# Stacked query and key copies in interleaved partitions, and paced row loads

### What does this kernel compute?

```python
def bitnet_linear(x, weight, scale_param):
    s = jnp.maximum(jnp.mean(jnp.abs(weight), axis=1), 1e-08)
    binary_w = jnp.sign(weight / s[:, None])
    y = jnp.einsum('bsi,oi->bso', x, binary_w)
    y = y * (s * scale_param)[None, None, :]
    return jnp.nan_to_num(y, nan=0.0, posinf=1000000.0, neginf=-1000000.0)
q = bitnet_linear(hidden_states, q_weight, q_scale)     # 32 heads of 32
k = bitnet_linear(hidden_states, k_weight, k_scale)     # 8 heads of 32, each for 4 query heads
v = bitnet_linear(hidden_states, v_weight, v_scale)
scores = jnp.einsum('bhqd,bhkd->bhqk', q, k) / np.sqrt(HEAD_DIM)
attn = jax.nn.softmax(scores, axis=-1)
out = jnp.einsum('bhqk,bhkd->bhqd', attn, v)
out = out.transpose(0, 2, 1, 3).reshape(b, s, HIDDEN)
return bitnet_linear(out, o_weight, o_scale)
```

### Which lines change?

The three copies of channel d go to partitions 3d, 3d+1 and 3d+2 of the stack, not to d, 32+d and 64+d. Row loads of the later groups, of the context and of seven of the output weight blocks wait until the last stack transfers issued ahead of them have landed. The four diagonals of a row step are made by one VectorE multiply with broadcasts and go through one matmul of 512 columns; the multiply is a step of its own (`diag_v`, `diag_o`), and the row steps of o move from behind the first group into its heads 51 to 62.

```diff
-    order += signs(VB + 1) + flip_sign(VB) + with_inside(q_parts(0, 0), 4, flip_sign(VB + 1))
+    order += signs(VB + 1) + flip_sign(VB) + [("diag_v",)] + with_inside(q_parts(0, 0), 4, flip_sign(VB + 1))
...
+            for i, at in ((0, 51), (1, 60)):
+                put(at, ("diag_o", i))
+                put(at + 1, ("row_o", i))
+                put(at + 2, ("row_o_out", i))
...
-        if g == 0:
-            order += [("row_o", 0), ("row_o_out", 0), ("row_o", 1), ("row_o_out", 1)]
...
+AFTER_STACK = ({("load", "x", g, m) for g in range(1, NG) for m in range(TILES)}
+               | {("load", "c", 0, m) for m in range(TILES)}
+               | {("wload", OB + i) for i in range(1, KB)})
...
# TensorE, row_v and row_o
-                for i in range(n):
-                    d = diag_first[which, at[0]] + i
-                    e.wait_ge(sem["diag"], d + 1)
-                    t = pe.matmul(J[:, i * P:(i + 1) * P], ones[:, :], tmp[d % 2][:, 0:P], start=True, stop=True)
-                    t.then_inc(full, 1) if i == n - 1 else t.then_inc(sem["row_set"], 1)
+                e.wait_ge(sem["diag"], number + 1)
+                pe.matmul(J[:, 0:n * P], ones[:, :], tmp[number % 2][:, 0:n * P], start=True, stop=True).then_inc(full, 1)
...
# VectorE, now in the steps diag_v and diag_o
-                    if which == "o" and i < 2:
-                        _, full, use = bank_of("row_o_out" if at[0] else "row_v_out", 0)
-                        e.wait_ge(full, use + 1)
-                    elif which == "o":
-                        e.wait_ge(sem["row_set"], 1 + 3 * at[0] + i - 1)
-                    dve.tensor_scalar(tmp[d % 2][:, 0:P], ident[:, :], chan[:, idx:idx + 1], None,
-                                      ALU.mult).then_inc(sem["diag"], 1)
+                if number > 1:
+                    _, full, use = bank_of("row_v_out", 0)
+                    e.wait_ge(full, use + 1)
+                dve.tensor_tensor(
+                    tmp[number % 2][:, 0:n * P].rearrange("p (i n) -> p i n", i=n),
+                    ident[:, :].rearrange("p (o n) -> p o n", o=1).to_broadcast([P, n, P]),
+                    chan[:, first:first + n].rearrange("p (i o) -> p i o", o=1).to_broadcast([P, n, P]),
+                    ALU.mult).then_inc(sem["diag"], 1)
...
# sync queue, ahead of a row load
+                if step in AFTER_STACK:
+                    e.wait_ge(stacked[stack % 2], 48 * (stack // 2 + 1))
...
# sync queue, k_out and q_out
-                        sp.dma_start(kst[a * HD:(a + 1) * HD, kt * (P // HD):(kt + 1) * (P // HD), :].bitcast(F32),
+                        sp.dma_start(kst[a:SUB:3, kt * (P // HD):(kt + 1) * (P // HD), :].bitcast(F32),
...
-                        sp.dma_start(qst[U % Q_STACKS][a * HD:(a + 1) * HD, :, :].bitcast(F32),
+                        sp.dma_start(qst[U % Q_STACKS][a:SUB:3, :, :].bitcast(F32),
```

More of the change, by code:

```diff
@@ L546, in build_program @@
     z_banks = bank[4:6]
-    names = ("consts scale_landed scale_mixed scale_cols abs chan mean_dve sign sign_set diag row_set "
+    names = ("consts scale_landed scale_mixed scale_cols abs chan mean_dve sign sign_set diag "
              "row_copied ln_stat ln_pow ln_done y_applied split_hi split_lo stack_hi stack_lo v_set "
@@ L709, in build_program @@
     row_numbers = {("v", 0): 0, ("o", 0): 1, ("o", 1): 2}
-    diag_first = {("v", 0): 0, ("o", 0): KT, ("o", 1): KT + 4}
     def tensor_program(e):
@@ L749, in tensor_program @@
                 n = min(4, ROW_FIRST[which][1])
+                number = row_numbers[which, at[0]]
                 e.wait_ge(sem["consts"], 4)
                 bank_free(e, kind + "_out", *at)
-                for i in range(n):
-                    d = diag_first[which, at[0]] + i
-                    e.wait_ge(sem["diag"], d + 1)
-                    t = pe.matmul(J[:, i * P:(i + 1) * P], ones[:, :], tmp[d % 2][:, 0:P], start=True, stop=True)
-                    t.then_inc(full, 1) if i == n - 1 else t.then_inc(sem["row_set"], 1)
+                e.wait_ge(sem["diag"], number + 1)
+                pe.matmul(J[:, 0:n * P], ones[:, :], tmp[number % 2][:, 0:n * P], start=True, stop=True).then_inc(full, 1)
             elif kind == "k":
@@ L1296, in vector_program @@
                     sem["y_applied"], 1)
-            elif kind in ("row_v", "row_o"):
+            elif kind in ("diag_v", "diag_o"):
                 which = kind[-1]
+                part = at[0] if at else 0
                 first, n = ROW_FIRST[which]
-                for i in range(min(4, n)):
-                    idx = first + 4 * at[0] + i
-                    d = diag_first[which, at[0]] + i
+                n = min(4, n)
+                first += 4 * part
+                number = row_numbers[which, part]
+                for idx in range(first, first + n):
                     e.wait_ge(sem["chan"], SIGN["sign", idx] + 1)
-                    e.wait_ge(sem["consts"], 3)
-                    if which == "o" and i < 2:
-                        _, full, use = bank_of("row_o_out" if at[0] else "row_v_out", 0)
-                        e.wait_ge(full, use + 1)
-                    elif which == "o":
-                        e.wait_ge(sem["row_set"], 1 + 3 * at[0] + i - 1)
-                    dve.tensor_scalar(tmp[d % 2][:, 0:P], ident[:, :], chan[:, idx:idx + 1], None,
-                                      ALU.mult).then_inc(sem["diag"], 1)
+                e.wait_ge(sem["consts"], 3)
+                if number > 1:
[6 more added lines that the diff above has]
+                    ALU.mult).then_inc(sem["diag"], 1)
             elif kind in ("row_v_out", "row_o_out"):
@@ L1622, in sync_program @@
         sp = e.eng
-        reload = []
+        reload, stack = [], None
         for kind, *at in ORDER:
@@ L1658, in sync_program @@
                 g, kt = at
-                s = STACK[(kind, *at)]
+                s = stack = STACK[(kind, *at)]
                 b = hl[s % 2]
```

### Where does the old version spend its time?

The page is one execution under the profiler, slowest core; times in us unless marked ns, Lnnn a source line. Parts: engine busy times, 40 slices in busy tenths (PEclk is TensorE's granted clock), DMA queues, the critical chain, the costliest instruction groups (busy, mean ns, idle before and its releaser), DMA issues.

```text
span 1485.5 us, 22620 instructions
## 1 busy us (share of the span) xinstructions
PE 1361.7 (92%) x8423; PEld 969.2 (65%) x8423; DVE 908.5 (61%) x1615; ACT 709.9 (48%) x1589; POOL 516.5 (35%) x457
## 2 busy tenths in 40 slices
PE   6788899899989998898889798778999999999998
PEld 4555455545555555557667676667888887887886
DVE  5578556835683668667486584663754754763645
ACT  4376503540354145437567475664544354354352
POOL 2047503760476156602121121123432432342230
PEclk9999899999999999999999999999999999999999
DMA  5786645665548455365546364436300310310121
GB/s 150 143 167 130 117 78 123 94 96 107 111 76 121 108 111 114 102 194 151 153 102 171 92 169 111 129 100 232 136 10 15 116 41 1 114 57 1 71 71 57
DMA packets 94881, 157.55 MB, mean 106 GB/s; under 512 B 9910, under 2 KB 49076, under 8 KB 94772
## 3 DMA queue, kind: packets, MB, share of 16 engines
q1 hardware_dynamic: 94772, 156.11, 44.1%
HBM read 82.15 MB, written 25.17 MB: 72 GB/s over the span
## 4 chain that ended last, share of the span: by engine, by line
PE 65%; DVE 12%; DMA 10%; ACT 5%; issue 5%; SPq 2%; POOL 1%; DVEq 0%; POOLq 0%; ACTq 0%
PE bank L1002 16%; PE bank L1014 8%; PE bank L918 7%; DMA q_stack<-hi_lo 5%; PE bank L790 5%; PE bank L903 3%; PE bank L744 3%; PE bank L824 3%; PE bank L839 2%; PE bank L804 2%; PE bank L1027 2%; PE bank L876 2%; PE bank L987 2%; PE bank L888 2%; PE bank L765 2%
## 5 line engine op out<-in xcount | busy, mean ns | idle before, releaser
L1556 POOL TENSOR_TENSOR fold<-wide 128x512 f32<-128x512 f32 x128 | 164.1, 1291 | 240.5 <-ACT wide L1082 221.3
L1082 ACT ACTIVATE wide<-bank 128x512 f32<-128x512 f32 x256 | 151.3, 597 | 141.7 <-PE bank L824 139.5
L1617 POOL TENSOR_TENSOR v_lo<-v_all,v_hi 128x512 fp32r<-128x512 f32 x88 | 122.7, 1395 | 233.6 <-ACT v_hi L1189 233.6
L1364 DVE TENSOR_REDUCE neg_top<-bank 128x2 f32<-128x512 f32 x256 | 171.0, 681 | 52.9 <-PE bank L804 51.5
L824 PE MATMUL bank<-q_stack,k_stack 98*128 98x512 f32 x256 | 138.4, 541 | 3.4 <-ACT wide L1082 2.6
L1002 PE MATMUL bank<-pT_hi,v_hi 128*128 128x512 f32 x352 | 137.3, 390 | 1.2 <-POOL v_lo L1617 1.2
L1002 PE MATMUL bank<-pT_hi,v_lo 128*128 128x512 f32 x352 | 137.2, 390 | 0.0
L1002 PE MATMUL bank<-pT_lo,v_hi 128*128 128x512 f32 x352 | 136.9, 389 | 0.0
L1513 DVE SCALAR_TENSOR_TENSOR inner<-bank,b_cols,inner 128x512 f32<-128x512 f32 x88 | 65.9, 749 | 111.3 <-PE bank L1002 108.0
L804 PE MATMUL bank<-k_stack,q_stack 96*128 96x256 f32 x512 | 111.0, 304 | 15.4 <-DMA q_stack<-hi_lo 9.7
L1099 ACT ACTIVATE wide<-bank,neg_max 128x256 f32<-128x256 f32 x256 | 120.0, 488 | 7.3 <-DVE neg_max L1392 7.3
(11 more groups left out here) (178 smaller groups left out, 3114.5 us busy)
## 6 DMA issues: line engine op xcount, KB each, us to landing
q_stack<-hi_lo SPq DMA_DIRECT2D x96, 256.0 KB, 6.4
xin<-x_scratch SPq DMA_DIRECT2D x32, 512.0 KB, 4.6
xq_stack<-xhi_lo SPq DMA_DIRECT2D x128, 128.0 KB, 2.4
x_res<-in_x SPq DMA_DIRECT2D x21, 512.0 KB, 5.0
x_scratch<-x_res SPq DMA_DIRECT2D x16, 512.0 KB, 2.9
xin<-in_ctx SPq DMA_DIRECT2D x16, 512.0 KB, 4.7
x_res<-x_scratch SPq DMA_DIRECT2D x16, 512.0 KB, 4.2
x_group<-x_scratch SPq DMA_DIRECT2D x32, 256.0 KB, 3.3
```

Of the source, the lines that this page charges most:

```text
L1082: act.activation(PT[m % PT_RING][:, :], tiles[m % 2][:, :], ACT.Exp).then_inc(sem["tile_exped"], 1)
L1364: dve.tensor_reduce(neg_top[U % 2][:, r, b, :], tops[n % 2][:, :].rearrange("p (a b) -> p a b", a=QT), AX.X, ALU.max, negate=True).then_in ...
L1556: pool.tensor_tensor(fold[f % FOLD_RING][:, :], PT[2 * f % PT_RING][:, :], PT[(2 * f + 1) % PT_RING][:, :], ALU.add).then_inc(sem["folded" ...
L1617: pool.tensor_tensor(lo[:, :, :, 0:n], inner_gu(f, n), hi[:, :, :, 0:n].bitcast(F32), ALU.subtract).then_inc(sem["iw_lo"], 1)
```

### How long did it take before?

| | before |
|---|---|
| median of 3 runs | 1490.9 us |
| profiled execution, its own time | 1487.32 us |
| its span | 1485.5 us |
| TensorE busy | 1361.7 us (92%) |
| VectorE / ScalarE / GpSimd busy | 61% / 48% / 35% |
| DMA q_stack<-hi_lo in the chain that ended last | 5% |
| mean DMA rate | 106 GB/s |

### What was expected?

The prediction took TensorE, busy 92% of the span, to bound the kernel, so only its real waits give time back. Stacks 6, output scales 6 and opening 3 sum to 15 us: 1476 us, between 1465 and 1487.

### What happened to the run time?

The changed kernel takes 1470.0 us (median of 4 runs, 1464.66 to 1477.15) against 1490.9 us (4 runs, 1489.54 to 1492.12): 20.9 us less. The profiled execution took 1464.66 us, with a span of 1462.9 us and a mean granted clock of 0.992 (before: 1487.32, 1485.5 and 0.993).

What follows compares the result with a forecast made beforehand.

Steps and rivals of the forecast that it cites:

- a limit on the partitions written: Stack transfers: 256 KB into 32 neighbouring partitions lands in 6.4 us (q_stack); spread over 96, about 3.5 us.
- 128 KB into 64 neighbouring partitions landing in 2.4 us: Profile figure for a stack transfer, taken as speaking for a limit on the partitions written.
- Six microseconds for the stacks: Score matmuls: landings about 3 us shorter remove all TensorE waits for q_stack and k_stack, 6 us net.
- three for the opening: Opening, 33 to 48 us, DMA engines full: shorter stacks let weights land earlier, 3 us.
- TensorE's 9.7 us of waits ahead of its scores: Before the scores: all that TensorE itself waited for stack transfers, at most 1.5 us at a time.
- a third back to the maxima on VectorE: Before the scores: the maxima stand close behind the stack waits and take back a third of the gain.
- Six microseconds for the output scales: End of group 0: eight diagonals become two multiplies and two matmuls inside the attention, 6 us, part of it clock.
- well under a microsecond: Claimed cost of each of the two multiplies and two matmuls once moved into the attention.
- Nothing for the pacing: Sync queue: paced row loads come some 3 us later but run several heads ahead, so nothing is counted.
- The slower outcome: Strided writes no faster, 23 paced loads holding the queue up to 6.4 us each: 1505 us; slower given 0.06.

### Why was the prediction right, and which term was too small?

The main cause of the measured gain is the rate of the stack transfers: with the interleaved copies put alone into the kernel before it took 1475.3 us instead of 1489.7, 14.4 of the 21 us. A 256 KB copy then lands in 3.7 us instead of 6.4 (median), and TensorE's score matmuls no longer wait for it. The merged and moved scale rows alone gave 1485.0 us, 4.6 us less (ratio 0.9953, 0.9938 to 0.9969). The forecast was 1476 us, 1465 to 1487; measured 1470.0. The sum held, although its reason for the faster copies was wrong and its term for the stacks too small.

**That a limit on the partitions written binds the stack transfers, and that 96 would land in about 3.5 us.** The figure was right (3.7); the reason was wrong, and that the pattern of this change satisfies the right one was luck. With two copies interleaved over partitions 0 to 63 landing was 5.8 us and the kernel took 1484.1; the same pattern over 32 to 95 landed in 4.6 us and took 1469.4. In these runs not the number of partitions decides but whether one transfer writes on both sides of partition 64; stride 3 over 0 to 95 happens to. The Trainium skill, "SBUF — State Buffer", section "Door 1: The DMA port swizzle", says that partitions 0 to 63 give a DMA no more ports than 0 to 31, and those runs agree: 98 to 158 GB/s in 32 neighbours, 92 to 150 over 0 to 63, 174 to 251 across 64. The forecast also leaned on 128 KB into 64 neighbouring partitions landing in 2.4 us, which is half the bytes and so weak evidence for it.

**Six microseconds for the stacks and three for the opening.** This is the term that was too small: 9 us forecast, 14.4 measured with the interleaved copies alone (11 to 20 by the interval of the ratio). The step that failed was to count TensorE's 9.7 us of waits ahead of its scores and to give a third back to the maxima on VectorE. Nothing was given back: VectorE's maxima kept TensorE 4.1 us from its matmuls in the changed kernel, as before. And 9.7 us was not all that the transfers cost. In the three late units of a group the loop of freeing, filling and using a query stack took 11.73 us where TensorE's work takes 10.75; that is 3.2 to 3.3 us a group and 9.7 in three groups, while the wait rows of the matmuls showed 2.5 for the second group. The rest of the profiled pair (one execution of each kernel) is smaller: 1.5 us at the first score of the opening, where the forecast had 3; 2.0 where 8 KB of maxima rows landed only after 9.80 us, issued behind three stack copies in the same queue; 1.2 at a stack near 120 us; and 1.4 at the ends of two groups, where the key stack had been on the chain. With the late units that is 15.8 us, which agrees with the 14.4.

**Six microseconds for the output scales.** Right as a net figure: 4.6 with the scale rows alone, 6.9 in the profiled pair. But two errors cancel in it. The place that the diagonals left gave about 11 us: from the last mix ahead of it to the next key projection TensorE needed 2.4 us instead of 12.4, and that projection 3.45 instead of 4.48 (the ten microseconds around had been 5.91 busy at a granted clock of 0.55, and are now full at 1.00). And the steps put into the attention did not cost "well under a microsecond" each: the multiply with broadcasts took 1.66 and 0.68 us, the 512-column matmul 1.10 us each time, and TensorE waited 1.8 us for the first, so that the two stretches between mixes around them grew by 2.9 and 1.2 us. With the rows alone the key stack (11.30 us to landing) became the next wait at the same place, which the faster stacks then took away.

**Nothing for the pacing.** Right. In the changed kernel the sync queue was held 45.0 us for stacks, 14 times, and no score matmul of TensorE waits for a stack; without the pacing the kernel took 1473.6 us, which its interval does not separate from 1470.0. The slower outcome that the forecast named (1505 us, paced loads holding up the small transfers behind strided writes that are no faster) did not come, and slow stacks would not have brought it: with copies interleaved over 0 to 63 the queue was held 86.6 us, and the kernel took 1484.1 us, no more than the 1485.0 with slow stacks and no pacing.

What stays open is a remainder of a few microseconds: the four times of the changed kernel lie 12.5 us apart, more than any part of the change but the interleaved copies.

### What carries over to other kernels?

Before spreading a tile over more partitions, look at which partitions one transfer writes: interleaving over 0 to 63 gained almost nothing here, the same pattern over 32 to 95 gained everything. A transfer needs to be only as fast as the loop around it: landings of 3.7 and 4.6 us gave the same time, and with both no score matmul waited for a stack. To price such a wait, take the period of the loop in the chain against the period of the work alone: it gave 3.3 us for three units, where the wait rows of the held matmuls gave 2.5 and those of their weight loads 3.8. And a step moved to another place has to be priced at both places: here the old place gave 11 us back and the new one took 4.

### What was not expected?

The four times of the changed kernel go with the mean granted clock: 1464.66 us at 0.992, 1466.55 at 0.991, 1473.51 and 1477.15 at 0.987. Part of this can be seen in the traces as short stretches at 0.50, the lower level of 1.2 GHz, behind a stretch in which TensorE had been waiting for the norm and transposes of the next group (busy 11.43 of 14 us in the second group of the kernel before). Such a stretch alone does not settle it: in the second group of the changed kernel it was busy 11.43 of 14 us as well, and no drop followed. Windows view of the kernel before, the same mix in the second and in the third group:

```profile
298.00:299.80 1.80, 1.80 (x21) 0.57 (x12) 0.69 (x1) 0.10 (x1) 1.80 (x2) 0.50 0.05 14
...
440.70:441.60 0.90, 0.90 (x21) 0.34 (x9) 0.69 (x1) 0.09 (x1) 0.90 (x2) 1.00 0.04 9
```

And of the changed kernel, in the third group and in the second:

```profile
417.00:418.80 1.80, 1.80 (x21) 0.56 (x13) 0.67 (x1) 0.00 (x0) 1.80 (x2) 0.50 0.02 5
279.80:280.70 0.90, 0.90 (x21) 0.34 (x9) 0.69 (x1) 0.09 (x1) 0.90 (x2) 1.00 0.04 9
```

Each kernel shows the drop in one of the two groups, and not in the same one. It makes that mix twice as long, and the step behind it comes some 1.6 us later; it is no part of the change. What the rest of the 12.5 us between the four times comes from is not shown.
